# Two-part graph network, 16 graphs in pairs: mask addition, rows of bounds, residual turns and a token turn at other places of the six steps

**Profile.** How to read it: one execution, slowest core, us unless ns; L and a number is a source line. 1 busy time by engine, 2 the same in 40 slices (tenths; PEclk the granted TensorE clock), 3 DMA queues, 4 the chain that set the end, 5 groups by cost and what they waited for, 6 DMA issues and landing times.

```text
span 2059.1 us, 30847 instructions
## 1 busy us (share of the span) xinstructions
PE 1884.9 (92%) x11009; PEld 1588.0 (77%) x11009; DVE 1556.0 (76%) x4920; ACT 1252.4 (61%) x1948; POOL 879.6 (43%) x703
## 2 busy tenths in 40 slices
PE   3899999999999989999899999999989999899995
PEld 2787877887787878778778787787877788778884
DVE  6677887688776797768877688667886678776755
ACT  2565656666656566675566665757656666566662
POOL 3355453435433444343534354433453435433450
PEclk9999999999999999999999999999999999999998
DMA  4001100011000110001100011000100011000100
GB/s 164 21 32 36 47 11 21 1 42 37 6 21 1 42 42 1 21 1 47 36 1 21 11 37 36 1 21 21 52 11 17 5 42 32 11 12 1 32 1 21
DMA packets 40625, 52.33 MB, mean 25 GB/s; under 512 B 2926, under 2 KB 30872, under 8 KB 40472
## 3 DMA queue, kind: packets, MB, share of 16 engines
q1 hardware_dynamic: 40472, 50.37, 7.7%
HBM read 41.97 MB, written 8.39 MB: 24 GB/s over the span
## 4 chain that ended last, share of the span: by engine, by line
PE 44%; DVE 35%; POOL 8%; ACT 7%; issue 5%; DMA 0%; DVEq 0%; POOLq 0%; ACTq 0%
PE acc L423 12%; PE acc L490 11%; PE ps_u L462 7%; PE acc L527 5%; DVE probs L917 5%; POOL columns L1234 4%; PE acc L509 3%; DVE probs L1046 2%; DVE stats L977 2%; DVE probs L1050 2%; POOL probs L1274 2%; DVE junk L885 2%; DVE stats L831 2%; DVE normed L949 2%; PE ps_t L386 1%
## 5 line engine op out<-in xcount | busy, mean ns | idle before, releaser
L490 PE MATMUL acc<-w_hi,gelu_hi 128*128 128x256 f32 x1536 | 469.1, 305 | 12.7 <-DVE gelu_lo L967 7.5
L706 ACT ACTIVATE g_full<-ps_u,vec_all 128x512 f32<-128x512 f32 x384 | 259.2, 688 | 339.3 <-PE ps_u L462 172.0
L423 PE MATMUL acc<-x_nat,probs 128*128 128x257 f32 x1536 | 387.6, 401 | 52.2 <-ACT probs L681 26.8
L490 PE MATMUL acc<-w_hi,gelu_lo 128*128 128x256 f32 x1536 | 433.7, 282 | 0.0
L490 PE MATMUL acc<-w_lo,gelu_hi 128*128 128x256 f32 x1536 | 433.0, 282 | 0.0
L1268 POOL TENSOR_TENSOR gelu_lo<-g_full,gelu_hi 128x512 fp32r<-128x512 f32 x240 | 310.5, 1302 | 284.2 <-ACT gelu_hi L714 225.0
L423 PEld LDWEIGHTS acc<-x_nat,probs 128*128 128x128 f32 x1536 | 283.5, 195 | 154.0 <-ACT probs L681 52.2
L1234 POOL TENSOR_TENSOR columns<-columns 128x4 f32<-128x4 f32 x128 | 135.8, 1061 | 560.6 <-DVE columns L846 560.6
L490 PEld LDWEIGHTS acc<-w_hi,gelu_hi 128*128 128x128 f32 x1536 | 292.2, 190 | 27.0 <-POOL gelu_lo L1268 11.1
L490 PEld LDWEIGHTS acc<-w_lo,gelu_hi 128*128 128x128 f32 x1536 | 292.8, 191 | 5.4
L490 PEld LDWEIGHTS acc<-w_hi,gelu_lo 128*128 128x128 f32 x1536 | 290.9, 189 | 0.0
(11 more groups left out here) (128 smaller groups left out, 3590.5 us busy)
## 6 DMA issues: line engine op xcount, KB each, us to landing
adj_in<-adj_dram SPq DMA_DIRECT2D x64, 256.0 KB, 2.7
x_nat<-x_dram SPq DMA_DIRECT2D x16, 512.0 KB, 5.4
x_res<-x_dram SPq DMA_DIRECT2D x16, 512.0 KB, 4.3
out_dram<-x_res SPq DMA_DIRECT2D x64, 128.0 KB, 1.7
x_res<-L_gnn_W_dram SPq DMA_DIRECT2D x5, 1024.0 KB, 5.4
mask_g<-L_gnn_W_dram SPq DMA_DIRECT2D x1, 1024.0 KB, 12.5
attn_row<-L_gnn_attn_w_dram SPq DMA_DIRECT2D x1, 512.0 KB
g_row<-L_gnn_g_dram SPq DMA_DIRECT2D x1, 384.0 KB
```

The lines of the kernel that those rows point to most:

```text
L423: last = pe.matmul(acc[side][c % 2][:, 0:D + 1], probs[:, j, c * P:(c + 1) * P], x_nat[:, side, j, :], start=(j == 0), stop=(j == NC - 1))
L490: last = pe.matmul(acc[side][c // 2][:, cols:cols + D], h[:, r, tok], w[:, layer, f, :], start=False, stop=(f == FC - 1 and i == 2), skip_ ...
L706: full = act.activation(g_full[:, f % 2, :], ps_u[f % 2][:, :], ACT.Gelu, bias=b1_col[:, layer, f:f + 1])
```

**Timings so far.**

- median of 3 runs: 2058.97 us (2058.65 to 2061.35)
- profiled execution, own time: 2060.88 us
- span of the profile: 2059.1 us
- mean granted TensorE clock: 0.987 of full speed
- TensorE matmul busy: 1884.9 us (92%)
- TensorE weight load busy: 1588.0 us (77%)
- VectorE busy: 1556.0 us (76%)
- ScalarE busy: 1252.4 us (61%)
- GpSimd busy: 879.6 us (43%)
- chain that ended last: TensorE 44%, VectorE 35%, GpSimd 8%, ScalarE 7%, issue 5%

**Reference program.**

```python
h = relu(layernorm(x))
mask = adj + eye(512) > 0                      # with the diagonal
for l in range(3):                             # h plays x here
    s = h @ w[l, :256] [:, None] + h @ w[l, 256:] [None, :] + b[l]
    a = softmax(where(mask, leaky(s), -inf), axis=-1)
    y = layernorm(h + a @ h, g1[l], beta1[l])
    h = layernorm(y + gelu(y @ W1[l] + b1[l]) @ W2[l] + b2[l], g2[l], beta2[l])
x = x + h
Wh = relu(layernorm(x)) @ W
e = leaky((Wh @ a1)[:, None] + (Wh @ a2)[None, :])
p = softmax(where(adj > 0, e, -9e15), axis=1)  # without the added diagonal
x = x + leaky(p @ Wh)
```

**Patch.**

- `final_mask` for side 1 moves from step 5 of its own pair (and the preparation of masks there) to step 0 of the next pair, behind the bounded scores. The diagonal would be overwritten by then, so in step 3 it is copied to `diag_kept`. The addition now reads and writes `mask_g`, which holds the kept copy of the mask, instead of reading `mask_t`. In step 5 the low part of activation 3 comes ahead of the mask preparation.
- In step 2 the two rows of bounds come ahead of down 2 (before: behind up 5). ScalarE copies the low row and h_last ahead of activation 4, and VectorE makes low part 4 behind the bounded scores.
- The residual turns of chunks 0 and 1 come ahead of up 2 (steps 0 and 5: chunk 0), where it was chunk 0 alone (steps 0 and 5: none).
- TensorE's wait for the copies of `wh` moves from the end of `project` to the front of `attend_out`.
- In step 4 down 6 comes ahead of the turn of normed tokens.
- In steps 4 and 5 `h_rest` (low part of the next step's input) moves into the middle of the layer scores.

`up_first` is also cut in two functions that are called one after the other; nothing is put between them, as `takes_down` and `leaves_down` are always False.

```diff
--- before.py
+++ after.py
@@
         gap_sq, top, squares, x0_shift, shift_g = mean_gap, s_max, var_eps, sg_j8, sg_j8
         per_layer = vec_all[:, VECS:VECS + 6 * LAYERS].rearrange("p (k l) -> p k l", l=LAYERS)
         bias_col, minus_mean = per_layer[:, 0:2, :], per_layer[:, 2:4, :]
+        diag_kept = vec_all[:, VECS + 2 * LAYERS:VECS + 2 * LAYERS + NC]
         both_col = per_layer[:, 4:6, :].rearrange("p k l -> p (k l)").rearrange("p (l k) -> p l k", l=LAYERS)
         stats = sb("stats", [P, NC, 6], F32)
         s_both = sb("s_both", [P, 2, NC], F32)
...
@@
                         if c == NC - 1:
                             last.then_inc(turned.sem, 1)
 
-            def up_first(n, layer):
-
-
+            def up_first_high(n, layer):
                 for k in range(KC):
                     pe.wait_ge(hi_ready.sem, hi_ready.at(n, k + 1))
                     for f in range(2):
@@
                         lhs = slice(f * P, (f + 1) * P)
                         pe.matmul(ps_u[f][:, :], w1_hi[:, layer, k, lhs], h_hi[:, k, :], start=(k == 0), stop=False)
                         pe.matmul(ps_u[f][:, :], w1_lo[:, layer, k, lhs], h_hi[:, k, :], start=False, stop=False)
+
+            def up_first_low(n, layer):
                 for f in range(2):
                     lhs = slice(f * P, (f + 1) * P)
                     for k in range(KC):
@@
                         last = pe.matmul(banks[c % 2][:, 0:D + 2], h_last[:, k, c * P:(c + 1) * P], w_last[:, k, :],
                                          start=(k == 0), stop=(k == KC - 1))
                     last.then_inc(wh_done.sem, 1)
+
+            def final_rows(g, banks):
                 pe.wait_ge(wh_copy.sem, wh_copy.at(g))
-
-            def final_rows(g, banks):
                 columns_to_rows(banks[1], wh[:, :, D]).then_inc(g_rows.sem, 1)
 
             def final_out(g, banks, chunks, step=None):
@@
 
             def start_of(s, pair):
                 n, side, layer = s.n, s.side, s.layer
-                up_first(n, layer)
+                up_first_high(n, layer)
+                if s.takes_down:
+                    down(n - 1, s.other, layer if side == 1 else (layer - 1) % LAYERS, 7)
+                up_first_low(n, layer)
 
                 pe.wait_ge(h_act.sem, h_act.at(n))
                 soon = s.attend and s.layer_a == 0 and not s.begins
                 if soon:
                     scores_row(n + 1)
-                else:
-                    residual(n, side, 0)
+                if s.masks_in is not None:
+                    pe.wait_ge(mask_ready.sem, mask_ready.at(s.masks_in, 2))
+                residual(n, side, 0)
+                if not soon:
+                    residual(n, side, 1)
                 up(n, layer, 2)
                 up(n, layer, 3)
-                down(n, side, layer, 0, s.late[0] if s.late is not None else None, s.masks_in, (0,) if not soon else ())
+                down(n, side, layer, 0, s.late[0] if s.late is not None else None, s.masks_in, (0,) if soon else (0, 1))
                 down(n, side, layer, 1)
                 if s.attend and s.late is None and (s.layer_a > 0 or s.begins):
                     scores_row(n + 1)
@@
                 early_turn = s.final is not None and not soon
                 if early_turn:
                     final_turn(s.final[0], free, n)
-                if soon:
+                if soon or early_turn:
                     bound_rows(n + 1)
                 down(n, side, layer, 2)
                 if early_turn:
                     project(s.final[0], free)
                 up(n, layer, 5)
-                if not soon:
+                if not soon and not early_turn:
                     bound_rows(n + 1)
                 if s.final is not None and soon:
                     final_turn(s.final[0], free, n)
@@
                 if s.late is not None:
 
                     pe.wait_ge(o_leaky.sem, o_leaky.at(s.late[0]))
+                if s.final is not None:
+
+                    pe.wait_ge(wh_copy.sem, wh_copy.at(s.final[0]))
                 attend_out(n + 1, other, s.layer_a, graph_a)
                 if not (s.prepare is not None and side == 0):
                     down(n, side, layer, 4)
@@
                     final_rows(s.final[0], free)
                 up(n, layer, 7)
                 down(n, side, layer, 5)
+                late_turn = (s.prepare is not None and side == 0)
+                if late_turn:
+                    down(n, side, layer, 6)
 
                 pe.wait_ge(q_ready.sem, q_ready.at(n + 1))
                 turn_tokens(normed, ln1_apply, h_tr, n + 1, ps_t)
-                down(n, side, layer, 6)
+                if not late_turn:
+                    down(n, side, layer, 6)
                 if s.prepare is not None:
                     mask_transposes(s.prepare, side, free)
-                down(n, side, layer, 7)
+                if not s.leaves_down:
+                    down(n, side, layer, 7)
 
             def closing_slot(s, pair):
                 n, side, layer = s.n, s.side, s.layer
@@
                     gelu(n, layer, 3)
                     if first and n + 2 < len(weight_loads):
                         high_part(n + 2)
+                    early_turn = s.final is not None and s.layer_a > 0
+                    if early_turn:
+                        low_row(n + 1)
+                        final_h(s.final[0], free)
                     gelu(n, layer, 4)
                     if s.final is not None and s.layer_a == 0:
                         final_apply(*s.final)
@@
                         final_low(s.ff_graph, free)
                         final_exps(s.ff_graph, range(NC))
                         continue
-                    if s.final is not None and s.layer_a > 0:
-                        final_h(s.final[0], free)
+                    if early_turn:
                         final_wh(s.final[0], free)
-                    low_row(n + 1)
+                    else:
+                        low_row(n + 1)
                     if s.final is not None and s.layer_a == 0:
                         final_h(s.final[0], free)
                         final_wh(s.final[0], free)
@@
                 dve.scalar_tensor_tensor(out=x0_shift[:, :], in0=mean[:, :], scalar=-1.0, in1=rstd_x[:, :],
                                          op0=ALU.mult, op1=ALU.mult).then_inc(ln0_shift.sem, 1)
 
-            def token_dots(source, row_i, row_j, init_i, init_j, to_i, to_j):
-                for c in range(NC):
+            def token_dots(source, row_i, row_j, init_i, init_j, to_i, to_j, chunks):
+                for c in chunks:
                     dve.tensor_tensor_reduce(junk[:, 2 * c * D:(2 * c + 1) * D], source(c), row_i, 1.0, init_i,
                                              ALU.mult, ALU.add, to_i[:, c:c + 1])
                     last = dve.tensor_tensor_reduce(junk[:, (2 * c + 1) * D:(2 * c + 2) * D], source(c), row_j, 1.0,
@@
                                       ALU.mult).then_inc(s_ready.sem, 1)
                     dve.wait_ge(s_ready.sem, s_ready.at(step_next))
 
-            def layer_scores(n, side, g):
+            def layer_scores(n, side, g, step=None):
                 dve.wait_ge(x0_ready.sem, x0_ready.at(g))
-                token_dots(lambda c: x_nat[:, side, c, 0:D], attn_row[:, 0, 0, :], attn_row[:, 0, 1, :],
-                           bias_col[:, 0, 0:1], 0.0, s_i, s_j).then_inc(s_ready.sem, 1)
+                for chunks in ((0, 1), (2, 3)):
+                    last = token_dots(lambda c: x_nat[:, side, c, 0:D], attn_row[:, 0, 0, :], attn_row[:, 0, 1, :],
+                                      bias_col[:, 0, 0:1], 0.0, s_i, s_j, chunks)
+                    if step is not None and chunks == (0, 1):
+                        h_rest(*step)
+                last.then_inc(s_ready.sem, 1)
                 dve.wait_ge(s_ready.sem, s_ready.at(n))
 
             def final_norm(g, side, n):
@@
                 dve.scalar_tensor_tensor(out=shift_g[:, :], in0=mean_g[:, :], scalar=-1.0, in1=rstd_g[:, :],
                                          op0=ALU.mult, op1=ALU.mult).then_inc(lng_shift.sem, 1)
 
-            def final_mask(g, side):
+            def final_mask(g, side, diag):
                 dve.wait_ge(mask_copied.sem, mask_copied.at(g))
                 for c in range(NC):
                     blk = slice(c * P, (c + 1) * P)
                     last = dve.scalar_tensor_tensor(out=mask_g[:, side, c, blk], in0=ident_b[:, :],
-                                                    scalar=diag_mask[:, side, c:c + 1],
-                                                    in1=mask_t[:, side, c, blk], op0=ALU.mult, op1=ALU.add)
+                                                    scalar=diag[:, c:c + 1],
+                                                    in1=mask_g[:, side, c, blk], op0=ALU.mult, op1=ALU.add)
                 last.then_inc(mask_g_ready.sem, 1)
                 dve.wait_ge(mask_g_ready.sem, mask_g_ready.at(g))
 
@@
```

(22 more changed lines are left out.)

**Effect.** The edit saved 1.3% of the run time.

The changed kernel takes 2033.47 us (median, 2032.32 to 2034.43) against 2060.05 us (2058.65 to 2061.35): a ratio of 0.9874, 95% interval 0.9862 to 0.9885, 26.6 us less. The profiled execution took 2034.00 us, its span is 2032.2 us.

The account below looks back on a forecast made before the run. TensorE is busy nearly all the time in the six middle pairs, so only its short waits can be won. Terms 0.4 + 0.7 + 0.6 + 0.2 = 1.9 us per pair, 13 us over seven, gave 2046 us, range 2035 to 2059.

Parts of the forecast that it names:

- Step 2: Waits for h_last, wh and probabilities, 1.77 us, removable by early rows; most returns as a new wait, 0.2 us counted.
- Mask addition: Step 5, most likely down 3: without it ahead, VectorE's low part comes in time, up to 1.08 us, 0.7 counted.
- Turn behind down 6: Most likely step 4: down 6 fills the 0.97 us wait before the turn of normed tokens, 0.6 us counted.
- Second residual turn: Ahead of up 2: fills at most 0.38 us of each wait, 0.76 us for two per pair, 0.4 counted.
- The wait for wh in step 0: Step 0: the wait only moves to the attention, whose exponentials stand behind the same copies; no gain counted.

Follow-up runs that it names:

- the step 2 part alone: Kernel before with only the early rows of bounds, their new ScalarE and VectorE order, and the moved wait for wh copies: 2046.09 us, ratio 0.9935.

**Why the forecast had the direction right and half the size.**

The forecast was 2046 us, 13 us less than before; measured were 2033.5 us, 26.6 us less. It added 1.9 us per pair over seven pairs from four parts. Main cause of the outcome: the early rows of bounds in step 2, with the wait for the copies of wh moved off the projection. These two put alone on the kernel before shortened step 2 from 41.17 to 39.16 us in each of seven pairs, 14 us, and brought the kernel to 2046.09 us, a ratio of 0.9935 (0.9918 to 0.9953). Steps are measured from the first matmul of one to that of the next; full clock means a step in which TensorE's granted clock didn't fall.

- **Step 2, forecast 0.2 us per pair, measured 1.99: the step that failed.** The forecast took 1.77 us of recorded waits (for h_last, for wh and for the probabilities) that the early rows could remove, and expected most of it back as a new wait for VectorE's bounds. The new wait did come, 1.41 us as recorded. What was mis-sized is the other side. Measured from start to start, the removed waits were worth 3.55 us: 1.11 ahead of the projection, 0.88 behind it, 1.56 around the attention. The forecast also left out the attention's second wait (0.31 us). The new wait costs 1.66 us by starts, so about 1.9 us remain. In the changed kernel with the rows put back late step 2 took 40.43 us, with only the wait for wh put back 39.94 us, against 39.18, so both belong to the gain. VectorE had stood 6.89 us with its bounds ready, because TensorE turned them only behind up 5; now the scores are made during the projection.
- **Mask addition, forecast 0.7 us per pair, measured 1.08.** The place of the wait was right (down 3 in step 5), the reason half right: the forecast had the low part of activation 3 come in time. With the addition back in step 5, step 5 grew from 39.32 to 40.40 us at full clock; with it back but low part 3 ahead of it, to 40.43 us, the wait of 1.08 us ahead of down 3 having moved to the attention (1.03 us). So the time of the four additions ahead of VectorE's scores is what counted, and the place of the low part nothing. In step 0 the addition costs nothing, as forecast: 41.88 us before, 41.85 after.
- **Turn behind down 6, forecast 0.6 us per pair, measured nothing.** Down 6 was to fill a wait of 0.97 us for the normed tokens. With down 6 put back behind the turn, steps 4 and 5 took 75.33 us together, against 75.28. TensorE reached VectorE's mask chunk and the low part of down 0 earlier and waited there. VectorE has work without a break there, 10.06 us with down 6 put back and 10.03 in the changed kernel. The forecast looked at the wait, not at the next thing that VectorE had to deliver.
- **Second residual turn, forecast 0.4 us per pair, 0.22 seen, in another step.** It was to fill waits ahead of up 2. The longest of these fell from 1.02 to 0.8 us in steps 1 and 3, but these steps stay at 43.80 and 43.79 us, and step 2 gained its 2.0 us without the residual. Step 4 gained: the stretch of down 0 and down 1, out of which the turn of chunk 1 went, is 0.22 us shorter, and up 2 starts no later. With down 6 put back step 4 takes 36.43 us, against 36.64 with the step 2 part alone. The second turn was not taken out by itself, so this is read from starts.
- **The wait for wh in step 0** only moved to the attention, as forecast: step 0 kept its length, before, after, and with the wait put back (41.85 us).
- **Not in the sum: the clock, about 3 us.** In the profile of the kernel before TensorE's granted clock fell to half for 3.4 us in step 5 of five of the pairs 0 to 6, in that of the kernel after in two. Such a step is 1.05 us longer (41.07 against 40.02 us before). That the change caused this isn't shown: with the wait for wh alone put back the clock fell in all seven, and that kernel lost 9.6 us where its step 2 explains 5.3.

Sum: 7 x 1.99 + 7 x 1.08 + 7 x 0.22 + 3 x 1.05 = 26.2 us of 26.9 in the spans. The earlier low part of the next input, which the forecast left out, took a wait of 0.17 us from the start of step 5, but with down 6 put back the rows of bounds start 12.59 us into step 5 as in the kernel before (12.59), behind a wait of 0.26 us instead of 0.10; no gain of it is seen.

**What to carry to other kernels.**

On an engine whose instructions overlap, price a wait by the start-to-start time around it against the same pieces without it, not by its recorded idle time: here 2.17 us recorded were 3.55 us. When a helper engine stands idle with its result ready (6.89 us here), look for the piece of the busy engine's order that holds it back, and move that piece even at the price of a short wait. And before counting a filled gap as won, look up what the same helper must deliver next, since steps 4 and 5 together gained nothing from it.

**What the runs showed of the hardware that was not expected.**

TensorE's granted clock fell to half in a kernel whose matmuls are busy for 92% of the span, and in pairs 1 to 6 always at the same place of step 5. The windows of two steps 5 of the kernel before, one at full clock and one with a fall (columns: stretch, length, busy us of PE, PEld, DVE, ACT, POOL with instructions, PEclk, DMA share, GB/s):

```profile
743.01:783.02 40.01, 35.65 (x222) 29.61 (x221) 36.12 (x108) 23.63 (x40) 20.09 (x16) 1.00 0.11 32
990.62:1031.69 41.07, 37.07 (x223) 30.84 (x221) 36.21 (x108) 23.65 (x40) 20.05 (x16) 0.96 0.09 31
```

Both steps hold the same work in the same order; one had 1.00 of the clock and the other 0.96, for 1.06 us. In the second the attention went on at 1017.54 us behind the step's longest wait, and the clock was at half from 1017.61 to 1021.02:

```profile
1017.54 5.42 PE L423 MATMUL acc<-x_nat,probs 128*128 128x257 f32 x16 [1.95 <-DVE normed L930]
1017.61:1021.02 3.41, 3.41 (x8) 2.76 (x9) 2.55 (x5) 1.75 (x4) 3.41 (x4) 0.50 0.00 0
```

The eight profiles have 56 steps 5 of pairs 0 to 6 and 29 such falls in them; each began 0.06 to 1.45 us behind the end of this wait (1.94 to 2.30 us). The steps without a fall have the same wait, so it doesn't decide alone whether the clock falls; what else does stays open. The levels in the records are 1.0 and 0.5 only (2.4 and 1.2 GHz). The Trainium skill ("TensorE: Matmul & The Clock Gate", Part 1) names these two states of the clock gate. These runs agree. In the steps 5 of pairs 0 to 6 there was one such fall in the profile with down 6 put back and there were seven in that with the wait for wh put back, and single executions of the kernel with the step 2 part alone spread from 2042.1 to 2046.93 us.
